# Routing in a mixture-of-experts kernel: 16 of 32 one-hot slot rows and the weighed expert rows on GpSimd

## What was changed

GpSimd makes 16 of a round's 32 slot rows (each with one comparison), and the two weighed copies of the expert rows; the scalar engine makes 16 slot rows, the vector engine none. On GpSimd the copy by the tile's number is one multiplication of two tensors, the second broadcast, where the scalar engine did eight scaled copies. In each round GpSimd weighs first and then makes the slot rows, and these wait for the slot sums of the round before.

```diff
--- before.py
+++ after.py
@@ -927,7 +927,7 @@
     CHOICES = SIDE * K0
     LAST = NCH // PAR - 1
     WIDTH = (SIDE + 1) * E0
-    BY_ACT = CHOICES - 8
+    BY_ACT = CHOICES // 2
     PARTS = 3
     with Scope(nc, "route") as s:
         gate_w = s.sb("gate_w", [128, E0], BF16)
@@ -1099,17 +1099,6 @@
                     act.wait_ge(rows_out[i % 2], 16 * (i // 2))
                 nc.scalar.activation(rows[:, i % 2, :, 0:D], var[:, :].rearrange("p (j c) -> p j c", c=D), ACT.Copy).then_inc(c.rows_read, 1)
 
-            def weigh(i):
-                at = i % 2
-                act.wait_ge(c.route, STEPS * i + MASKED - 2)
-                if i > 1:
-                    act.wait_ge(c.slots_added, i - 1)
-                nc.scalar.activation(by_expert[:, at, 1], by_expert[:, at, 0], ACT.Copy, scale=g.t("row_no")[:, 0:1])
-                for j in range(SIDE):
-                    last = nc.scalar.activation(by_expert[:, at, 2, j * K0:(j + 1) * K0], by_expert[:, at, 0, j * K0:(j + 1) * K0],
-                                                ACT.Copy, scale=float(i * SIDE + j))
-                last.then_inc(c.spread, 1)
-
             def spread(i, some):
                 act.wait_ge(c.cleared, 2)
                 act.wait_ge(c.slot, i + 1)
@@ -1130,7 +1119,6 @@
                 squares(i + 1)
                 scores(i)
                 copy_rows(i)
-            weigh(0)
             for i in range(0, LAST + 1):
                 if i + 2 <= LAST:
                     modulate(i + 2)
@@ -1144,8 +1132,6 @@
                     copy_rows(i + 2)
                 spread(i, range(11, BY_ACT))
                 hit(i)
-                if i < LAST:
-                    weigh(i + 1)
 
         @block.vector
         def _(dve):
@@ -1231,12 +1217,6 @@
                     dve.wait_ge(c.off, PARTS * i)
                     dve.wait_ge(c.by_slot_rest, i)
                 nc.vector.tensor_reduce(slot[:, :], own[:, :, :, :].rearrange("p j c e -> p (j c) e"), AX.X, ALU.add).then_inc(c.slot, 1)
-                dve.wait_ge(c.slot, i + 1)
-                if i > 0:
-                    dve.wait_ge(c.slots_added, i)
-                for n in range(BY_ACT, CHOICES):
-                    last = nc.vector.tensor_scalar(by_slot[:, n, :], iota[:, :], slot[:, n:n + 1], None, ALU.is_equal)
-                last.then_inc(c.by_slot_rest, 1)
 
             norm(0)
             norm(1)
@@ -1257,6 +1237,31 @@
                 .then_inc(c.tail, 1)
             dve.wait_ge(c.tail, 3)
             nc.vector.tensor_copy(g.slot_token[:, :], held[:, 1, :])
+
+        @block.gpsimd
+        def _(pool):
+            def weigh(i):
+                at = i % 2
+                pool.wait_ge(c.route, STEPS * i + MASKED - 2)
+                if i > 1:
+                    pool.wait_ge(c.slots_added, i - 1)
+                nc.gpsimd.tensor_scalar(by_expert[:, at, 1], by_expert[:, at, 0], g.t("row_no")[:, 0:1], None, ALU.mult)
+                nc.gpsimd.tensor_tensor(by_expert[:, at, 2].rearrange("p (j c) e -> p j (c e)", c=K0),
+                                        by_expert[:, at, 0].rearrange("p (j c) e -> p j (c e)", c=K0),
+                                        g.t("tile_no")[:, i * SIDE:(i + 1) * SIDE, None].to_broadcast([128, SIDE, K0 * E0]), ALU.mult)\
+                    .then_inc(c.spread, 1)
+
+            def slot_rows(i):
+                pool.wait_ge(c.slot, i + 1)
+                pool.wait_ge(c.slots_added, i)
+                for n in range(BY_ACT, CHOICES):
+                    last = nc.gpsimd.tensor_scalar(by_slot[:, n, :], iota[:, :], slot[:, n:n + 1], None, ALU.is_equal)
+                last.then_inc(c.by_slot_rest, 1)
+
+            pool.wait_ge(c.cleared, 2)
+            for i in range(0, LAST + 1):
+                weigh(i)
+                slot_rows(i)
 
 
 def experts_phase(nc, dram, g):
```

## The computation

```python
E, K, T = 32, 4, 512
C = 2 * T * K // E                       # 128 slots for each expert
logits = (X @ gate_w.T).astype(jnp.float32)
scores = jax.nn.sigmoid(logits)
_, idx = jax.lax.top_k(scores + bias[None, :], K)
w = jnp.take_along_axis(scores, idx, axis=-1)
w = w / jnp.clip(jnp.sum(w, axis=-1, keepdims=True), 1e-12, None)
eid = idx.reshape(-1)
onehot = (eid[:, None] == jnp.arange(E)[None, :]).astype(jnp.int32)
pos = jnp.take_along_axis(jnp.cumsum(onehot, axis=0) - 1, eid[:, None], axis=1)[:, 0]
valid = pos < C
xe = jnp.zeros((E, C, D), x.dtype).at[eid, posc].add(jnp.where(valid[:, None], Xrep, 0))
```

## Where the time went without the edit

| | |
|---|---|
| median of 3 runs | 2162.29 us (2162.22 to 2165.14) |
| the profiled execution's own time | 2162.33 us |
| its span in the profile | 2159.6 us |
| granted TensorE clock, mean | 0.881 |
| busy over the span: PE, DVE, ACT, POOL | 79%, 75%, 62%, 54% |
| routing phase | from about 636 to 822 us of the span |
| busy from 724 to 744 us: PE, DVE, ACT, POOL | 15.66, 17.36, 17.31, 0 us |

### Profiler output for the unedited kernel

One profiled execution on the slowest core, in us unless ns is written; L12 is line 12 of the kernel. 1 busy time (PEld: TensorE's weight loads), 2 busy tenths in 40 slices (PEclk: granted clock), 3 DMA queues, 4 the chain that ended last, 5 costly groups with the idle time before them and its releaser, 6 DMA issues. The chain is left out here.

```text
span 2159.6 us, 44204 instructions
## 1 busy us (share of the span) xinstructions
PE 1702.3 (79%) x13783; PEld 1346.8 (62%) x13783; DVE 1613.1 (75%) x4636; ACT 1337.6 (62%) x3234; POOL 1163.2 (54%) x1240
## 2 busy tenths in 40 slices
PE   5589999999966655839996677777778833999994
PEld 5478788787843442425663455555557733999993
DVE  7679999999966882438986899999957741555554
ACT  4467777777745993218883688888736522555551
POOL 3177777778730004851334588888835774444440
PEclk8699999999986757969998899999977756999996
DMA  3000000000022112342100000000041111222218
GB/s 116 14 2 2 2 2 2 2 2 2 2 98 87 37 37 56 47 103 78 59 20 0 1 1 1 1 1 1 1 172 36 50 61 55 67 64 66 64 51 237
DMA packets 103364, 92.08 MB, mean 43 GB/s; under 512 B 11696, under 2 KB 93616, under 8 KB 102432
## 3 DMA queue, kind: packets, MB, share of 16 engines
q1 hardware_dynamic: 80128, 62.84, 9.5%
q0 software_dynamic: 14560, 22.24, 3.9%
q10 hardware_dynamic: 8448, 4.20, 0.7%
HBM read 46.32 MB, written 42.91 MB: 41 GB/s over the span
## 5 line engine op out<-in xcount | busy, mean ns | idle before, releaser
L2263 POOL TENSOR_TENSOR delta_A<-delta_A,delta_sW 128x256 f32<-128x256 f32 x256 | 193.6, 756 | 79.5 <-ACT delta_sW L2110 53.6
L2033 PE MATMUL delta_u<-delta_m,tables_sb 128*128 128x256 f32 x512 | 166.7, 407 | 82.0 <-DVE delta_m L2183 82.0
L2883 POOL DMA_INDIRECT choice_rows<-ffn_y,ffn_xg x135 | 128.9, 955 | 171.2 <-DVE ffn_y L2990 167.7
L645 ACT ACTIVATE attn_p_att<-attn_score,attn_mx 128x224 f32<-128x224 f32 (+7 forms) x512 | 146.1, 396 | 107.3 <-DVE attn_mx L735 107.3
L630 ACT ACTIVATE attn_p_geo<-attn_kp_wide,attn_geo_cols 128x32 f32<-128x32 f32 (+6 forms) x448 | 179.5, 502 | 0.0
L2110 ACT ACTIVATE delta_sW<-delta_W,tables_sb 128x256 f32<-128x256 f32 x256 | 126.7, 506 | 80.2 <-DVE delta_W L2205 76.3
L573 PE MATMUL attn_score<-attn_k,attn_q_diag 128*128 128x64 f32 (+5 forms) x1024 | 175.4, 314 | 0.0
L2033 PEld LDWEIGHTS delta_u<-delta_m,tables_sb 128*128 128x128 f32 x512 | 87.3, 190 | 132.8 <-DVE delta_m L2183 126.0
L2029 PE MATMUL delta_u<-delta_v_own,tables_sb 128*128 128x256 f32 x512 | 154.1, 383 | 8.7 <-DVE xnT L2170 8.7
L587 PE MATMUL attn_out<-attn_turned,attn_v_diag 64*64 64x256 f32 (+7 forms) x4096 | 142.4, 288 | 14.6 <-DVE attn_turned L756 12.0
L573 PEld LDWEIGHTS attn_score<-attn_k,attn_q_diag 128*128 128x128 f32 x1024 | 147.5, 191 | 7.2
(11 more groups left out here) (399 smaller groups left out, 4905.7 us busy)
## 6 DMA issues: line engine op xcount, KB each, us to landing
ffn_xg<-rows SPq DMA_DIRECT2D x135, 66.0 KB, 1.9
acc<-route_zero SPq DMA_DIRECT2D x10, 832.0 KB
comb_rows<-choice_rows SPq DMA_DIRECT2D x32, 256.0 KB
rows<-route_rows SPq DMA_DIRECT2D x8, 640.0 KB, 3.4
load_rows<-in_x SPq DMA_DIRECT2D x16, 256.0 KB, 3.8
bT<-acc SPq DMA_DIRECT2D x16, 256.0 KB, 4.2
qT<-acc SPq DMA_DIRECT2D x16, 256.0 KB, 4.9
x_kept<-xT SPq DMA_DIRECT2D x16, 256.0 KB, 2.1
```

What stands on the lines that cost most here:

```text
L645: last = nc.scalar.activation(p_att[:, gr, PAIR_OFF[n]:PAIR_OFF[n] + SLOT * (n + 1)], score[at][:, c:c + SLOT * (n + 1)], ACT.Exp, bias=mx ...
L2033: nc.tensor.matmul(corrections(h, pp % 2), g.t("same_head"), m1[:, h].rearrange("p t d b -> p (t d b)"), start=False, stop=True).then_inc( ...
L2263: nc.gpsimd.tensor_tensor(A[:, t % 8], A[:, (t - 1) % 8], sW[:, t % RING], ALU.add).then_inc(k.A, 1)
L2883: nc.gpsimd.indirect_dma_start(g.choice_rows, bass.IndirectOffsetOnAxis(xg[:, n % RING, D:D + 1].bitcast(U32), 0), y[:, n % RING, :], None ...
```

## Timing with the edit

The kernel needs nearly the same time, 0.36% more.

The changed kernel is slower: median 2173.11 us (2165.28 to 2177.55, 17 runs) against 2165.14 us (2161.01 to 2172.98, 17 runs) for the kernel before, a ratio of 1.0036 with a 95% interval of 1.0025 to 1.0046, so about 8 us: little, but clear of the noise. I had forecast 2157 us, and faster. The profiled execution took 2176.81 us, its span 2174.4 us, the mean granted clock was 0.875. It is one of the longer executions: 4.5 us of it were lost between the first and the third norm, where GpSimd has hardly begun. The two intervals between these norms took 19.7 us each, and the granted clock was 0.50 from 650 to 690 us of the span; in the kernel before they took 17.6 and 17.3 us, and the clock was 0.70 from 650 to 685 us.

What follows compares the result with a forecast made beforehand. The prediction took middle routing rounds to be bound by a loop of vector engine, scalar engine and variance matmuls, so only the last two gain: 2162.3 - 7 saved + 2 for stalls = about 2157 us, range 2149 to 2170.

Steps and rivals of the forecast that it cites:

- 7 us saved in the last two rounds: Last two routing rounds, without a norm: fewer scalar rows, shorter hit and earlier choice save at most 7.7 us, counted as 7.
- 2 us for stalls: Norm's root steps in the middle rounds: a GpSimd weighing meeting them lengthens the loop 0.4 us in each of five rounds.
- The middle rounds gain nothing from shorter queues: Middle routing rounds, a loop of some 18.3 us: removed work lies off it; the vector engine merely waits about 2.4 us.
- three one-element additions of 799 ns: Vector additions beside a GpSimd addition in the earlier trace: 799 ns each against 150 to 190, read as engines excluding each other.
- The strongest case that I had set against my forecast: Norm: weighing meets root steps fully every round, 3 us each, 15 less 7 saved, 2170 us; slower overall given 0.26.
- In choosing, the slack swallows the stalls: Vector engine's choosing in the middle rounds: stalls beside GpSimd cost nothing, as a wait of 1.05 us follows.
- GpSimd's slot row costs 0.371 us and its round 9.8 us: GpSimd in each round: 16 rows 5.9 us, two copies about 3.9; fits in 18.3 us but sets the last round's end.

## Review

### Why the prediction was wrong

The main cause of the loss is that GpSimd's weighing of the expert rows stalls the vector engine, which is on the loop that sets the length of a middle round. With the weighing alone on GpSimd and all slot rows as before, the kernel took 2171.2 us, 6.2 us more than the 2165.0 us of before; with the slot rows alone on GpSimd, 1.9 us more, with an interval that includes no difference; the whole change costs 8 us.

The forecast was 7 us saved in the last two rounds less 2 us for stalls. Both terms failed: the 7 us never came, and the stalls cost several times what I had counted. Step by step:

- *The middle rounds gain nothing from shorter queues, because the vector engine waits for the variance matmuls in any case.* Right. With the slot rows alone on GpSimd the five middle rounds took 93.8 us against 92.9 before, and the vector engine's waits for the variance grew from 6.9 to 12.2 us in all. In the changed kernel the scalar engine was busy for 10.9 to 11.1 us of a middle round instead of 15.8 to 17.8, and that too only became idle time.
- *A weighing that meets the root steps of the norm (the short vector instructions that make the inverse root of the variance) costs 0.4 us in each of five rounds, 2 us.* This is the term for the stalls that failed. I had the mechanism and priced it far too low: the five norms took 31.6 us instead of 22.9, 8.7 us more, or 1.7 us each. Where a round's variance matmuls took 3.75 us, the round lasted 20.9 and 22.4 us instead of 18.3 to 20.0. The price stood in the trace of before. I had read three one-element additions of 799 ns beside a GpSimd addition; that is a mean of 1045, 1191 and 160 ns. The first two ended within 0.03 us of the end of a GpSimd addition (at 964.29 and 965.52 us), and the third began after the second of them:

```profile
962.46 3.05 POOL L1894 TENSOR_TENSOR bT<-bT,qT 128x512 f32<-128x512 f32 x2 [1.74 <-DMA qT<-acc]
963.26 2.46 DVE L1779 TENSOR_TENSOR proj_tap_sums<-proj_tap_sums,proj_taps 128x1 f32<-128x1 f32 x3
```

  So the price of a meeting was what is left of the GpSimd instruction, here up to 1.9 us, and not some tenths. The strongest case that I had set against my forecast, the weighing on the root steps in every round, had the right mechanism and too high a price (3 us each, 15 us in all); that its 2170 us is still below what was measured comes from the 7 us that it too counted as saved.
- *In choosing, the slack swallows the stalls.* Wrong: with only the weighing on GpSimd, where it falls into the choosing, the choosing took 2.7 us longer in each round against a slack of 0.03 to 2.78 us, 1.4 us in the mean, and all five rounds took 19.9 to 20.0 us. I had set the slack beside no number for the stall.
- *GpSimd's slot row costs 0.371 us and its round 9.8 us.* A row cost 0.66 us, and the two copies 4.75 us instead of 3.9, so that GpSimd had 15.3 us to work in a round. In the changed kernel this put its weighing late, onto the norm's root steps; with the weighing alone on GpSimd it came right behind the one-hot expert rows, in the choosing.
- *The last two rounds give 7 us.* This is the other term that failed, and in the trace it missed by more: from the last norm to the copy of the slot sums the changed kernel took 48.5 us instead of 43.8. The last rounds ran at GpSimd's 16.0 us each, where they had taken 14.5 us. With the slot rows alone on GpSimd they took 14.3 us and this stretch 45.3 us, so the shorter rows of the scalar engine and the earlier choosing saved nothing: GpSimd's rows took their place. When the vector engine took 8 of GpSimd's 16 rows in the last two rounds, the stretch fell to 44.6 us, but the time stayed at 2174.3 us; how much of the 8 us the end costs is not settled by a time.

The two profiles differ by 8.7 us from the third norm's product to the copy of the slot sums (145.4 less 136.7). That agrees with the 8 us of the medians, but partly by luck. Up to rounding it is made of +8.7 for the norms, +4.7 for the end and -4.6 for the rest of the middle rounds, and most of the last figure is the granted clock: the variance matmuls of the five rounds took 13.9 us in the changed kernel's profile and 17.7 us before, because three groups instead of one ran above a granted clock of 0.50. Two profiles of the same middle rounds, in the changed kernel and in the one with help in the last two rounds, differed by 6 us, again with the slow variance matmuls in two rounds of one and four of the other. What carries the cause are the durations of single instructions, which repeat, the rounds compared at the same length of the variance matmuls, and the medians. A kernel in which GpSimd made both weighed copies with two tensors took 2180.5 us, but most of what its middle rounds lost was waiting for variance matmuls that were slow in all five, so it counts for the direction alone.

The Trainium skill, "GPSIMD Engine Reference", section "Key points", says that GpSimd shares its SBUF interfaces with VectorE and contends with instructions that have two SBUF inputs or run in a two-port mode. By that page the trace agrees in the main: the last root step, the mask and the normalized rows, each with two inputs, were held (0.19 to 2.00, 0.29 to 1.09, 0.43 to 1.85 us), while the transpose, the reciprocal and the reduction kept their times (1.25, 0.20, 0.42 us). The first root step, with one input and a constant, was held too (0.19 to 1.01 us); whether it runs in such a mode no run shows. The same page, section "Engine selection", calls one-input operations on GpSimd "roughly line-rate", against VectorE. Here the trace disagrees: a comparison of 128 elements with a scalar for each partition took 0.66 us on GpSimd and 0.17 us on the vector engine (1.39 us for eight in a row); the measurement decides.

### What to carry to other kernels

An engine that looks idle is not free if its instructions hold those of the engine on the critical loop. A held instruction shows in the trace as a long one and not as a wait, so look for vector instructions that lengthen beside GpSimd, one by one and not by their mean. Take what is left of the GpSimd instruction as the price of each meeting, and compare the sum with the slack of the stretch in which they will meet. Long GpSimd instructions are the ones to keep away from the loop; the same engine's many short ones (16 rows of 0.66 us, 1.9 us of time in all) did little harm. And take the price of an operation from a row with the same types and kind of scalar, or allow a factor of two.

### What the runs showed of the hardware that was not expected

- A vector instruction with one tensor input and a constant can be held too: the first root step (`TENSOR_SCALAR`, 128x32) took 1.01 us beside GpSimd's scalar multiplication, and 1.78 us beside its multiplication of two tensors, instead of 0.19.
- GpSimd's multiplication of two tensors held the vector engine until its end: a root step that began with it took 2.00 us instead of 0.19, and the GpSimd instruction 1.89 us.
- Its multiplication by a per-partition scalar (2.84 us) held root steps only for its first 1.15 us and then let seven of them, some with two inputs, run at 0.18 to 0.19 us. But in the next round of the same trace the first root step came 1.9 us into it, after a transpose, and was held to its end:

```profile
743.10 2.84 POOL L1248 TENSOR_SCALAR route_by_expert<-route_by_expert,tables_sb 128x1024 bf16<-128x1024 bf16 x1
743.70 1.25 DVE L1151 STREAM_TRANSPOSE route_turned_var<-route_var 128x1024 f32<-128x1024 f32 x1 [3.74 <-PE route_var L1021]
744.98 1.00 DVE L1153 TENSOR_SCALAR route_root_v<-route_turned_var 128x32 f32<-128x32 f32 x1
```

  In the kernel with only the weighing on GpSimd, the total (L1199), 2.4 us in and after a reduction, was held to the end as well (0.67 us instead of 0.17). In both cases the instruction in front of the held one was of a kind that is not held itself; what decides between the two outcomes isn't shown.
- On GpSimd the multiplication by a per-partition scalar (128x1024 bfloat16) took 2.86 us and the one by a second, broadcast tensor 1.89 us: one input was dearer than two.
